# Two PSUM rings in an attention and mixture-of-experts kernel: banks shared by reader, feed-forward tiles in one slot, results by 128 tokens

## The chip, the cores and the metric

The kernel runs on one core of one Trainium2 chip. The metric is the device time of one execution in microseconds (us). The profile covers one execution; its engines are TensorE (PE, with its weight loads PEld), VectorE (DVE), ScalarE (ACT), GpSimd (POOL) and SyncE (SP, which issues nearly all DMAs).

## What is computed

The input is 8 sequences of 512 tokens with 128 channels. After a layer norm, an attention with a memory term (16 heads of width 8, keys and values shared by two heads) gives `s`, and a mixture of 8 experts, of which each token uses 2, gives `g`:

```python
xn = _layernorm(x, axis=-1)
# attention, per head n, and the memory term
scores = jnp.einsum('bsnd,btnd->bnst', q4, k4) * scale
probs = jax.nn.softmax(scores, axis=-1)
a_dot = jnp.einsum('bnst,btnd->bsnd', probs, v4)
a_mem = (num / den).reshape(B, S, QH, D_HEAD)
s = a_dot * (1.0 - w) + a_mem * w
# experts: the two best of 8, weighted by a softmax of their logits
h1 = jax.nn.gelu(jnp.einsum('bth,efh->btef', xn, w1) + b1, approximate=False)
expert_outputs = jnp.einsum('btef,ehf->bteh', h1, w2) + b2
g = _silu(mixed_output)
x = x + s * g
```

## The kernel before

Every engine has its program written out by hand, and engines wait for each other by counting semaphores. A front part makes the normed rows, queries, keys, values, the memory term and the routing, and scatters each token's normed row to two places in DRAM (`x_slots`, 64 scatters by GpSimd, line 531), sorted by expert in 20 blocks of 512 rows.

The main loop walks slots k = -11 to 257. A unit is 4 heads of one sequence (32 units); it has 8 pairs, a pair being two heads by 128 rows. In slot k the engines do for attention:
- TensorE (`scores`, lines 908 to 936) makes the scores of pair k + 11, twice 32 x 512, from which VectorE takes the row maxima (line 783, 128 x 1024), and then the turned scores of pair k (line 935), from which ScalarE makes the exponentials (line 634, 128 x 1024).
- In odd slots k = 8u - 3 TensorE turns unit u's maxima (line 943), VectorE splits them into two parts (lines 790, 792), and SP writes both into rows of the queries (line 434); `m_rows` lets slot 8u begin.
- In even slots TensorE sums probabilities times values (line 1001). ScalarE copies a unit's sums out in slot 8u + 8 (line 641), TensorE turns them in slot 8u + 9 (line 950), and VectorE divides (lines 797, 801).

Block n of the experts begins in slot 21 + 10n, its "offset 0": TensorE turns its rows (line 959) and ScalarE copies them (line 647). At offsets 2, 4, 6 and 8 TensorE makes one of four hidden tiles (line 976) and VectorE adds the bias (line 809). At offset 11 ScalarE loads a table, does the exact gelu on 128 x 2048, and loads the exponential's table again (lines 627, 628). At offset 21 (block 19: 13) TensorE makes the whole result, 16 matmuls into one bank (line 989), VectorE adds a bias (line 817), and GpSimd gates the rows and scatters them (line 543). Offset 21 of a block is offset 11 of the next, so its result stands in the slot of the next gelu. In each engine's program the work of a slot stands in the order scores or maxima, turned maxima, output, rows, hidden, sums, result, with ScalarE's gelu ahead of its exponentials.

PSUM has 8 banks of 512 f32 per partition. Once the first pairs are through, maxima use banks 0 and 1, exponentials 2 and 3, sums 4, turned maxima and outputs 5, rows 6, hidden tiles 6 and 7, results 7. TensorE therefore begins a slot only when VectorE's last maxima and ScalarE's last exponentials are both done:

```python
if i >= LEAD:
    pe.wait_ge(max_ready, i)
...
if k >= 1:
    pe.wait_ge(p_ready, k)
```

Around the loop, SP loads the keys and queries of the first four units ahead of slot -11. At slot 230 it reads the experts' rows back, and slots 240 to 255 also form silu and the product with `s`.

## Time and profile before

| | us |
|---|---|
| median of 3 runs | 732.2 |
| lowest, highest | 731.85, 734.86 |
| the profiled execution's own time | 729.14 |
| its span, first to last instruction | 727.3 |
| PE busy | 540.4 (74%) |
| DVE busy | 475.6 (65%) |
| ACT busy | 419.1 (58%) |
| POOL busy | 218.7 (30%) |

No engine is busy throughout. The page gives busy time per engine, the chain of work that ended last, and groups of instructions; the timeline gives start and length of each. A matmul group's length in the timeline is a little more than the time until TensorE goes on, since ends are modelled; the distance between two starts is the safer measure. The granted clock of TensorE was 0.881 on average; it is at one of two levels, 1.2 or 2.4 GHz, and a tall 32 x 512 matmul takes 0.50 us at the higher one and 0.79 us at the lower one in the timeline.

### The profile page before, as it was taken

What the parts mean: (1) busy time and instruction counts of PE and PEld (TensorE: products, weight loads), DVE (VectorE), ACT (ScalarE), POOL (GpSimd) and SP (SyncE); (2) the same over time, 40 slices, a digit from 0 to 9 for tenths busy, and PEclk for the clock granted to TensorE, in tenths of its full rate; (3) what the DMA queues carried; (4) which work ended last, traced back from release to release, by engine and by line L of the source; (5) the groups of instructions that cost most, each with busy time, mean ns of one, the idle gap of its engine ahead of it and who ended that gap; (6) DMA issues with size and microseconds to landing.
All of it is one profiled execution on the core that took longest, in us unless ns stands there. A gap on an engine that the chain in (4) does not pass through costs nothing.

```text
span 727.3 us, 10649 instructions
## 1 busy us (share of the span) xinstructions
PE 540.4 (74%) x3444; PEld 264.0 (36%) x3444; DVE 475.6 (65%) x768; ACT 419.1 (58%) x467; POOL 218.7 (30%) x270
## 2 busy tenths in 40 slices
PE   0847536777788878888888788888788888776674
PEld 0823211122344434443444344434443444341121
DVE  5587764667666776667656766586667666736653
ACT  2525303556577667775767567666666576635552
POOL 3427757400031133213311332032312331243234
PEclk9969755779799999999999999999999999987755
DMA  9717641123223423234232333232351323214403
GB/s 265 206 41 220 182 136 58 42 69 86 71 67 104 110 82 93 82 101 116 76 94 75 104 96 105 73 77 69 95 133 55 94 59 104 66 33 124 117 6 110
DMA packets 69796, 70.82 MB, mean 97 GB/s; under 512 B 15984, under 2 KB 49008, under 8 KB 69744
## 3 DMA queue, kind: packets, MB, share of 16 engines
q1 hardware_dynamic: 65136, 60.65, 30.5%
q0 software_dynamic: 4608, 9.51, 4.0%
q8 instruction: 28, 0.46, 0.3%
q14 instruction: 24, 0.20, 0.1%
HBM read 45.85 MB, written 23.74 MB: 96 GB/s over the span
## 4 chain that ended last, share of the span: by engine, by line
DVE 39%; PE 29%; ACT 12%; issue 11%; SPq 5%; DMA 3%; POOL 1%; ACTq 0%; DVEq 0%; POOLq 0%
DVE neg_max L783 28%; PE ps L929 14%; PE ps L1001 6%; DVE h_f L809 4%; PE ps L989 4%; ACT h_f L627 3%; ACT probs L634 2%; ACT L628 2%; ACT L627 2%; DMA k_rows<-k_split 2%; SPq L380 1%; PE ps L877 1%; SPq L388 1%; SPq L368 1%; PE ps L935 1%
## 5 line engine op out<-in xcount | busy, mean ns | idle before, releaser
L634 ACT ACTIVATE probs<-ps 128x1024 f32<-128x1024 f32 x256 | 261.8, 1023 | 248.1 <-PE ps L935 248.1
L783 DVE TENSOR_REDUCE neg_max<-ps 128x2 f32<-128x1024 f32 x256 | 312.3, 1223 | 118.5 <-PE ps L929 115.9
L929 PE MATMUL ps<-k_rot,q_stack 32*128 32x512 f32 x512 | 139.9, 543 | 132.0 <-DVE neg_max L783 105.8
L1001 PE MATMUL ps<-probs,v_pair 128*32 128x512 f32 x1024 | 158.6, 696 | 1.1 <-ACT probs L634 1.1
L929 PEld LDWEIGHTS ps<-k_rot,q_stack 32*128 32x128 f32 x512 | 52.2, 197 | 285.4 <-DVE neg_max L783 218.3
L935 PE MATMUL ps<-q_stack,k_rot 32*128 32x512 f32 x512 | 140.9, 546 | 4.0 <-ACT probs L634 3.9
L543 POOL DMA_INDIRECT y_tokens<-y_rows,y_ids x80 | 78.2, 977 | 33.5 <-issue 18.3
L976 PE MATMUL ps<-x_cols,scratch 128*128 128x256 f32 x320 | 87.3, 396 | 0.0
L989 PEld LDWEIGHTS ps<-scratch,h_f 128*128 128x128 f32 x640 | 77.8, 202 | 22.2 <-issue 22.2
L989 PE MATMUL ps<-scratch,h_f 128*128 128x128 f32 x640 | 81.6, 288 | 0.0
L552 POOL TENSOR_TENSOR att<-att,o_tmp 128x128 f32<-128x128 f32 x31 | 14.9, 480 | 193.7 <-DVE o_tmp L801 193.5
L531 POOL DMA_INDIRECT x_slots<-xn,slots x64 | 62.6, 978 | 19.6 <-issue 18.9
L817 DVE TENSOR_TENSOR y_rows<-ps,b_rows 128x512 f32<-128x512 f32 x20 | 13.8, 692 | 82.5 <-PE ps L989 77.3
L537 POOL CAST y_ids<-x_rows 128x4 uint32<-128x4 f32 x20 | 3.7, 187 | 212.1 <-DVE y_rows L817 212.1
L976 PEld LDWEIGHTS ps<-x_cols,scratch 128*128 128x128 f32 x320 | 55.0, 192 | 14.1 <-issue 9.8
L935 PEld LDWEIGHTS ps<-q_stack,k_rot 32*128 32x128 f32 x512 | 51.4, 197 | 15.4 <-ACT probs L634 13.5
L809 DVE TENSOR_TENSOR h_f<-ps,bias 128x512 f32<-128x512 f32 x80 | 54.2, 678 | 1.0 <-PE ps L976 1.0
L627 ACT ACTIVATE h_f<-h_f 128x2048 f32<-128x2048 f32 x20 | 38.2, 1910 | 0.2
L1001 PEld LDWEIGHTS ps<-probs,v_pair 128*32 128x32 f32 x1024 | 21.2, 114 | 37.0 <-issue 35.3
L627 ACT ACT_TABLE_LOAD x20 | 25.7, 1283 | 0.3
L628 ACT ACT_TABLE_LOAD x20 | 25.7, 1283 | 0.3
L950 PE MATMUL ps<-consts,pv_sb 128*128 128x128 f32 x128 | 23.3, 310 | 0.7 <-ACT pv_sb L641 0.7
(101 smaller groups left out, 388.3 us busy)
## 6 DMA issues: line engine op xcount, KB each, us to landing
scratch<-in_w_experts SPq DMA_DIRECT2D x80, 256.0 KB, 2.6
x_slots<-pads SPq DMA_DIRECT2D x20, 260.0 KB, 6.9
x_rows<-x_slots SPq DMA_DIRECT2D x20, 260.0 KB, 3.2
q_stack<-q_rows SPq DMA_DIRECT2D x128, 36.0 KB
q_rows<-q_split SPq DMA_DIRECT2D x16, 256.0 KB
b_rows<-in_b_experts SPq DMA_DIRECT2D x40, 64.0 KB, 3.5
xs<-in_x SPq DMA_DIRECT2D x8, 256.0 KB, 4.1
k_rows<-k_split SPq DMA_DIRECT2D x16, 128.0 KB
```

Of the source, the lines that this page charges most:

```text
L531: pool.indirect_dma_start(out=x_slots, out_offset=bass.IndirectOffsetOnAxis(ap=slots[:, k, t:t + 1], axis=0), in_=xn[:, t, :], in_offset=N ...
L543: pool.indirect_dma_start(out=y_tokens, out_offset=bass.IndirectOffsetOnAxis(ap=y_ids[:, n % 2, q:q + 1], axis=0), in_=y_rows[:, q, :], in ...
L627: A.activation(h, h, ACT.Gelu).then_inc(gelu_ready, 1)
L628: A.activation(warm[:, 0:1], eps[:], ACT.Exp)
L634: A.activation(probs[:, 4 * (c % 2) + j:4 * (c % 2) + j + 2, :], ps[:, 2:4, :], ACT.Exp, scale=SCALE)\
L783: V.tensor_reduce(neg_max[:, u % 2, 4 * j + c:4 * j + c + 5:4], ps[:, bank:bank + 2, :], AX.X, ALU.max, negate=True).then_inc(max_ready, 1)
L809: V.tensor_tensor(h_f32[:, n % 2, f, :].rearrange("p (h s) -> p h s", h=2), ps[:, 6 + f % 2, :].rearrange("p (h s) -> p h s", h=2), bias[: ...
L929: T.matmul(ps[:, max_bank(i) + j - j0, :], q_stack[r, u % 4, P * c:P * (c + 1)], k_rot[r, u // 2 % 3, :], start=True, stop=True).then_inc( ...
L935: T.matmul(ps[:, 2 + j - j0, :], k_rot[r, u // 2 % 3, P * c:P * (c + 1)], q_stack[r, u % 4, :], start=True, stop=True).then_inc(st_psum, 1)
L976: ins = T.matmul(ps[:, 6 + f % 2, r], w1[:, n % 2, h, P * f:P * (f + 1)], x_cols[:, r], start=True, stop=True)
L989: ins = T.matmul(ps[:, 7, r], h_f32[:, n % 2, f, r], w2[:, n % 2, q // 2, P * f:P * (f + 1)], start=(f == 0 and q == 0), stop=(f == FT - 1 ...
L1001: ins = T.matmul(ps[32 * j:32 * j + 32, 4, :], v_pair[:, u // 2 % 2, c, VW * j:VW * j + 32], probs[:, 4 * (c % 2) + j, :], start=(c == 0), ...
```

## The change

PSUM is divided by reader. VectorE's tiles of all kinds (maxima, turned maxima, outputs, hidden tiles, results) go in turn through two places of two banks (0 and 1, 2 and 3); ScalarE's (exponentials, rows) through three single banks, 4 to 6; the sums move to bank 7. `readers()` numbers all tiles in the order of the slots. TensorE waits for the reader of tile i - 2 (VectorE) or i - 3 (ScalarE). Exponentials are made per head, 128 x 512, instead of two heads at once. All four hidden tiles of a block stand at offset 1, one ahead of the slot's sums and three behind them; offset 1 is offset 11 of the block before, the slot of its gelu. The result is made in four parts of 128 tokens at offsets 12, 14, 16 and 18 (block 19: in slots 223 to 226), with one addition each on VectorE. GpSimd gates and scatters behind the last part. SP issues the keys and queries of units 2 and 3, and the third keys, behind the first maxima rows (in slots -2 and 0) instead of ahead of the loop.

```diff
 def hidden_at(k):
-    for f in range(FT):
-        n = block_at(k, 2 + 2 * f)
...
+    return block_at(k, 1)
...
 def result_at(k):
...
+    last = k - (MOE_FIRST + MOE_STEP * BLOCKS + 2)
+    if 0 <= last < 4:
+        return BLOCKS - 1, last
+    for q in range(4):
+        n = block_at(k, MOE_STEP + 2 + 2 * q)
+        if n is not None and n < BLOCKS - 1:
+            return n, q
+    return None
...
+def vector_bank(*item):
+
+    return 2 * (VECTOR[item] % 2)
+
+
+def scalar_bank(*item):
+
+    return 4 + SCALAR[item] % 3
...
-            load_keys(1)
-            for u in range(2, 4):
-                load_queries(u)
-            load_keys(2)
             for k in range(-LEAD, LAST):
+                if k == -2:
+                    load_keys(1)
+                    load_queries(2)
                 slot(k)
...
-                    act.wait_ge(st_psum, 2 * (k + 1))
...
+                    for t in (2 * k, 2 * k + 1):
+                        act.wait_ge(scalar_full, SCALAR["exp", t] + 1)
...
+                        A.activation(probs[:, t % 8, :], ps[:, scalar_bank("exp", t), :], ACT.Exp, scale=SCALE)\
+                         .then_inc(scalar_free, 1)
...
+            def free_vector(*item):
+
+                if VECTOR[item] >= 2:
+                    pe.wait_ge(vector_free, VECTOR[item] - 1)
+
+            def free_scalar(*item):
+
+                if SCALAR[item] >= 3:
+                    pe.wait_ge(scalar_free, SCALAR[item] - 2)
...
-                    if i >= LEAD:
-                        pe.wait_ge(max_ready, i)
-                    elif i >= 2:
-                        pe.wait_ge(max_ready, i - 1)
+                    free_vector("maxima", i)
...
-                    if k >= 1:
-                        pe.wait_ge(p_ready, k)
+                    free_scalar("exp", 2 * k + 1)
...
+            def result(n, q):
+
+                if q == 0:
+                    pe.wait_ge(gelu_ready, n + 1)
+                    pe.wait_ge(w2_in[n % 2], PART_IN * (n // 2 + 1))
+                free_vector("result", n, q)
                 for f in range(FT):
-                    for q in range(4):
...
+                    ins = T.matmul(ps[:, vector_bank("result", n, q), 0:DM], h_f32[:, n % 2, f, P * q:P * (q + 1)],
+                                   w2[:, n % 2, q // 2, P * f:P * (f + 1)], start=(f == 0), stop=(f == FT - 1))
+                ins.then_inc(vector_full, 1)
```

The TensorE program around one gelu slot, before. The first two lines are a block's offset 0 (scores, then rows); then the gelu slot with sums and the whole result; then offset 2 with an output and the first hidden tile, and the next two slots.

```order
L935 MATMUL ps<-q_stack,k_rot 128x512 x2
L959 MATMUL ps<-consts,x_rows 128x128 x4
L929 MATMUL ps<-k_rot,q_stack 128x512 x2
L935 MATMUL ps<-q_stack,k_rot 128x512 x2
L1001 MATMUL ps<-probs,v_pair 32x512 x4
L989 MATMUL ps<-scratch,h_f 128x128 x16
L929 MATMUL ps<-k_rot,q_stack 128x512 x2
L935 MATMUL ps<-q_stack,k_rot 128x512 x2
L950 MATMUL ps<-consts,pv_sb 128x128 x4
L976 MATMUL ps<-x_cols,scratch 128x256 x2
L929 MATMUL ps<-k_rot,q_stack 128x512 x2
L935 MATMUL ps<-q_stack,k_rot 128x512 x2
```

The same place of TensorE's program after the change (L967 and L974 are the scores, L996 the rows, L1007 hidden tiles, L1030 sums, L988 the output, L1018 a result part).

```order
L974 MATMUL ps<-q_stack,k_rot 128x512 x2
L996 MATMUL ps<-consts,x_rows 128x128 x4
L967 MATMUL ps<-k_rot,q_stack 128x512 x2
L974 MATMUL ps<-q_stack,k_rot 128x512 x2
L1007 MATMUL ps<-x_cols,scratch 128x256 x2
L1030 MATMUL ps<-probs,v_pair 32x512 x4
L1007 MATMUL ps<-x_cols,scratch 128x256 x6
L967 MATMUL ps<-k_rot,q_stack 128x512 x2
L974 MATMUL ps<-q_stack,k_rot 128x512 x2
L988 MATMUL ps<-consts,pv_sb 128x128 x4
L1018 MATMUL ps<-scratch,h_f 128x128 x4
```

The gelu slot now holds the next block's four hidden tiles, and the result of the block whose gelu it is follows in quarters.

SP's program at the start of the loop, before: the last stores of the front part, and the first of the loads that stand ahead of the first maxima rows (8 + 16 + 8 loads in all).

```order
L368 DMA q_rows<-q_split 16x8x512 x2
L372 DMA k_rows<-k_split 8x8x512 x2
L388 DMA k_rot<-k_rows 16x512
L388 DMA k_rot<-k_rows 8x512
L388 DMA k_rot<-k_rows 16x512
L388 DMA k_rot<-k_rows 8x512
```

The same place after the change.

```order
L401 DMA q_rows<-q_split 16x8x512 x2
L405 DMA k_rows<-k_split 8x8x512 x2
L467 DMA q_stack<-m_hi 4x4x128
L467 DMA q_stack<-m_lo 4x4x128
L421 DMA k_rot<-k_rows 16x512
L421 DMA k_rot<-k_rows 8x512
```

The first maxima rows now stand ahead of those 32 loads.

## Rows read from the trace of the kernel before

**Rows 1.** The page, the chain that ended last: shares by engine and line
```profile
DVE neg_max L783 28%; PE ps L929 14%; PE ps L1001 6%; DVE h_f L809 4%; PE ps L989 4%; ACT h_f L627 3%; ACT probs L634 2%; ACT L628 2%; ACT L627 2%; DMA k_rows<-k_split 2%; SPq L380 1%; PE ps L877 1%; SPq L388 1%; SPq L368 1%; PE ps L935 1%
```

**Rows 2.** Groups by form: busy us, mean ns, idle before and its releaser
```profile
L634 ACT ACTIVATE probs<-ps 128x1024 f32<-128x1024 f32 x256 | 261.8, 1023 | 248.1 <-PE ps L935 248.1
...
L641 ACT COPY pv_sb<-ps 128x512 f32<-128x512 f32 x32 | 18.7, 585 | 3.7 <-PE ps L1001 3.7
...
L801 DVE TENSOR_TENSOR o_tmp<-ps,rden 128x128 f32<-128x128 f32 x32 | 9.3, 291 | 1.1
```

**Rows 3.** Timeline, slots of the middle: start us, length us, engine, line
```profile
352.37 0.50 PE L929 MATMUL ps<-k_rot,q_stack 32*128 32x512 f32 x2 [0.81 <-ACT probs L634]
...
352.90 1.23 DVE L783 TENSOR_REDUCE neg_max<-ps 128x2 f32<-128x1024 f32 x1 [0.62 <-PE ps L929]
...
352.97 1.02 ACT L634 ACTIVATE probs<-ps 128x1024 f32<-128x1024 f32 x1 [0.75 <-PE ps L935]
...
354.19 0.50 PE L929 MATMUL ps<-k_rot,q_stack 32*128 32x512 f32 x2 [0.25 <-DVE neg_max L783]
...
354.62 1.06 PE L1001 MATMUL ps<-probs,v_pair 128*32 128x512 f32 x8
...
356.03 0.50 PE L929 MATMUL ps<-k_rot,q_stack 32*128 32x512 f32 x2 [0.34 <-DVE neg_max L783]
...
356.96 1.03 PE L976 MATMUL ps<-x_cols,scratch 128*128 128x256 f32 x4
```

**Rows 4.** Timeline of ACT, then of PE, in the gelu slot before those
```profile
346.59 1.28 ACT L627 ACT_TABLE_LOAD   x1
...
351.22 1.01 ACT L634 ACTIVATE probs<-ps 128x1024 f32<-128x1024 f32 x1
...
347.72 3.84 PE L989 MATMUL ps<-scratch,h_f 128*128 128x128 f32 x32
```

**Rows 5.** Timeline, slots at the lower clock
```profile
117.53 0.79 PE L929 MATMUL ps<-k_rot,q_stack 32*128 32x512 f32 x2
...
119.68 0.80 PE L929 MATMUL ps<-k_rot,q_stack 32*128 32x512 f32 x2 [1.34 <-DVE neg_max L783]
...
120.41 1.94 PE L1001 MATMUL ps<-probs,v_pair 128*32 128x512 f32 x8
...
122.27 0.79 PE L929 MATMUL ps<-k_rot,q_stack 32*128 32x512 f32 x2
```

**Rows 6.** Timeline, the start: first maxima rows, slot 0, last scatter
```profile
99.37 0.28 DVE L792 TENSOR_TENSOR m_lo<-ps,m_hi 16x128 fp32r<-16x128 f32 x1
...
108.85 0.56 SPq L434 DMA_DIRECT2D q_stack<-m_lo  x1
...
110.69 0.79 PE L929 MATMUL ps<-k_rot,q_stack 32*128 32x512 f32 x2 [10.69 <-DMA q_stack<-m_lo]
...
135.51 0.96 POOL L531 DMA_INDIRECT x_slots<-xn,slots  x1 [0.30 <-issue]
```

**Rows 7.** Timeline: PE's scores of slots 22, 32, 42, 52, 222 and 245
```profile
159.56 0.50 PE L929 MATMUL ps<-k_rot,q_stack 32*128 32x512 f32 x2 [0.57 <-DVE neg_max L783]
...
178.81 0.71 PE L929 MATMUL ps<-k_rot,q_stack 32*128 32x512 f32 x2 [0.75 <-DVE neg_max L783]
...
204.01 0.50 PE L929 MATMUL ps<-k_rot,q_stack 32*128 32x512 f32 x2 [0.32 <-DVE neg_max L783]
...
227.47 0.50 PE L929 MATMUL ps<-k_rot,q_stack 32*128 32x512 f32 x2 [0.74 <-DVE neg_max L783]
...
632.83 0.76 PE L929 MATMUL ps<-k_rot,q_stack 32*128 32x512 f32 x2 [1.10 <-DVE neg_max L783]
...
691.33 0.79 PE L935 MATMUL ps<-q_stack,k_rot 32*128 32x512 f32 x2
```

**Rows 8.** Waits: who waited for whom, us in total, times, longest
```profile
DVE y_rows L817 <- DMA y_tokens<-y_rows,y_ids: 5.2, 1, 5.2
```

**Rows 9.** Busy us by stretch: PE, PEld, DVE, ACT, POOL, granted clock, DMA share, GB/s
```profile
300.00:400.00 100.00, 82.77 (x583) 44.89 (x581) 65.52 (x81) 67.42 (x69) 23.17 (x31) 0.97 0.31 87
...
700.00:728.00 28.00, 16.26 (x62) 4.23 (x54) 11.05 (x15) 10.77 (x14) 12.85 (x9) 0.50 0.26 75
```

More of the change, by code:

```diff
@@ L141, in result_at @@
 def result_at(k):
-    if k == MOE_FIRST + MOE_STEP * (BLOCKS - 1) + MOE_STEP + 3:
-        return BLOCKS - 1
-    n = block_at(k, 2 * MOE_STEP + 1)
-    return n if n is not None and n < BLOCKS - 1 else None
+    last = k - (MOE_FIRST + MOE_STEP * BLOCKS + 2)
[6 more added lines that the diff above has]
+    return None
 def first_part_at(k):
@@ L173, in second_part_at, with readers @@
     return None
-def max_bank(i):
-    return 2 * (i % 2) if i < LEAD else 0
+def readers():
+    vector, scalar = {}, {}
+    for k in range(-LEAD, LAST):
+        if has_pair(k + LEAD):
+            vector["maxima", k + LEAD] = len(vector)
+        if has_pair(k):
+            for j in range(2):
+                scalar["exp", 2 * k + j] = len(scalar)
+        u = unit_at(k, -3)
+        if u is not None:
+            vector["turned maxima", u] = len(vector)
+        u = unit_at(k, 9)
+        if u is not None:
+            vector["output", u] = len(vector)
+        n = block_at(k, 0)
+        if n is not None:
+            scalar["rows", n] = len(scalar)
+        n = hidden_at(k)
+        if n is not None:
+            for f in range(FT):
+                vector["hidden", n, f] = len(vector)
+        nq = result_at(k)
+        if nq is not None:
+            vector["result", *nq] = len(vector)
+    return vector, scalar
+VECTOR, SCALAR = readers()
+def vector_bank(*item):
+    return 2 * (VECTOR[item] % 2)
+def scalar_bank(*item):
+    return 4 + SCALAR[item] % 3
 def build(nc, x, wq, wk, wv_router, mem_block, mem_weight, w_experts, b1_experts, b2_experts, consts_in, out):
@@ L420, in second_part @@
                 if n >= 2:
-                    sp.wait_ge(y_ready, n - 1)
+                    sp.wait_ge(vector_free, VECTOR["result", n - 2, 3] + 1)
                 for h in range(2):
@@ L430, in maxima_rows @@
             def maxima_rows(u):
-                sp.wait_ge(m_ready, u + 1)
+                sp.wait_ge(vector_free, VECTOR["turned maxima", u] + 1)
                 for row, part in ((24, m_hi), (25, m_lo)):
@@ L440, in slot @@
                 u = unit_at(k, 0)
-                if u is not None and u >= 1 and has_unit(u + 3):
-                    sp.wait_ge(st_psum, 16 * u)
+                if u is not None and has_unit(u + 3):
+                    if u >= 1:
+                        sp.wait_ge(scalar_full, SCALAR["exp", 16 * u - 1] + 1)
                     load_queries(u + 3)
@@ L555, in slot @@
                         pair_values(u // 2 + 2, (u + 3) // 4)
-                n = result_at(k)
-                if n is not None:
-                    result_rows(n)
+                nq = result_at(k)
+                if nq is not None and nq[1] == 3:
+                    result_rows(nq[0])
                 if FINAL <= k + 4 and (k - FINAL) % 2 == 0 and (k + 4 - FINAL) // 2 < BATCH:
@@ L1015, in slot @@
                     turn_rows(n)
-                nf = hidden_at(k)
-                if nf is not None:
-                    hidden(*nf)
+                n = hidden_at(k)
+                if n is not None:
+                    hidden(n, 0)
                 uc = sums_at(k)
@@ L1021, in slot @@
                     sums(*uc)
-                n = result_at(k)
                 if n is not None:
-                    result(n)
+                    for f in range(1, FT):
+                        hidden(n, f)
+                nq = result_at(k)
+                if nq is not None:
+                    result(*nq)
             pe.wait_ge(mem_used, BATCH)
```

155 lines of the change are left out of this document (65 added, 90 removed).

## The prediction

> **What bounds the kernel now.** I read the chain of work that ended last first [rows 1]: VectorE's maxima stand in it with 28% and TensorE's scores for them with 14%, so the two take turns. The timeline shows how [rows 3]. TensorE starts the scores at 352.37, VectorE starts reducing at 352.90 and ScalarE its exponentials at 352.97; TensorE may write again at 354.19, 1.29 after the reduction began. A slot is 0.53 + 1.29 = 1.82, in which VectorE idles 0.62 and TensorE most of the time. A second bank pair for VectorE could hide the 0.53. The busy time by stretch [rows 9] says what is behind it: in 300 to 400 us TensorE is busy for 83 of 100 us, VectorE for 66, ScalarE for 67. So TensorE's work allows at most some 17% there, if nobody ever made it wait. The slot of the gelu is bound otherwise: ScalarE's table load at 346.59, the gelu, the second load and the first exponentials last until TensorE is let go at 352.37 [rows 3, 4], and the result (3.84) fits inside.
>
> **The pieces of a slot.** At full clock TensorE needs 354.62 - 354.19 = 0.43 for the four score matmuls and about 0.99 for the sums (between 0.93, half the 122.27 - 120.41 = 1.86 of the lower clock, and the length 1.06) [rows 3, 5]. A hidden tile takes 0.96 (length 1.03 less 0.07 of modelled end), a quarter of a result 3.84/4 = 0.96 [rows 3, 4]. For an exponential on 128 x 512 no row exists. The nearest is ScalarE's copy of that size out of PSUM, 0.585 [rows 2]; half of 1.023 is 0.51, and two of them cannot be cheaper than one large one, so the bounds are 0.51 and, by doubling the distance to the copy, 0.66. I take 0.585. TensorE is let go 1.15 after the start of a 1.01 one [rows 3, 4], so 0.14 behind the end, here 0.72 after the start. The Trainium skill (ScalarE: Activation LUTs, section "What ACT_TABLE_LOAD costs") has a fixed part of 186 ns and 0.833 ns per element, 0.61 for 512; the trace's 1.023 at 1024 is near its 1.04, and with 0.61 the sum would be about 1 us longer.
>
> **A plain slot after the change.** TensorE waits for maxima two tiles back and for the exponential three tiles back, that is the first one of the slot before. From the start T: first exponential T+0.60, TensorE free to go on at T+1.32; second released at T+1.91. An odd slot is 1.32. An even slot waits for the second exponential before its sums, 0.59 + 0.99 = 1.58. A pair of slots is 2.90 where it was 356.03 - 352.37 = 3.66. VectorE needs about 1.2 per slot and no longer decides. At the lower clock the pair was 122.27 - 117.53 = 4.74 [rows 5]; afterwards the even slot stays at 2.59 (scores 0.73, sums 1.86, TensorE without a gap), and the odd one is 0.60 + 0.29 (a longer matmul) + 0.72 = 1.61, together 4.20. In odd slots with turned maxima or an output, the ring has one tile more between two pairs of maxima: the next maxima wait for the present ones, 1.82 again, 0.5 more than a plain odd slot. Two in eight slots.
>
> **A block of ten slots.** Offset 0 starts at 0. ScalarE: exponentials 0.60 to 1.77, copy of the rows to 2.36, gelu chain 351.22 - 346.59 = 4.63 to 6.99 [rows 4], next exponential released at 7.7. TensorE meanwhile: scores of the gelu slot at 1.9, first hidden tile at 2.5, sums, three more tiles, done at 2.5 + 4 x 0.96 + 0.99 = 7.3. The hidden tiles cost nothing, since ScalarE's chain hides them; without that cover they would cost 3.8. The former result slot loses its result, but ScalarE had set its length anyway. The eight slots behind are four pairs of an odd one with a quarter result and an even one. A result is one more tile in VectorE's ring, so the odd slot is 1.82 again; the even slot is 0.43 + 0.99 = 1.42. Four pairs: 13.0. Where turned maxima or an output stand in the same odd slot, the quarter has to wait for that slot's maxima: 1.82 + 0.96 = 2.78, 0.96 more, and this meets two slots of each block (2.5 in ten slots, 4 of 5 odd ones with a result). Together 7.7 + 13.0 + 1.9 = 22.6. Before, a block at full clock took 227.47 - 204.01 = 23.46 [rows 7]. **So the ring gives back, in the slots with results, most of what it wins in the plain ones: 0.86 per block.** VectorE's four small additions (0.29 each, [rows 2], for one of 0.69) fall into its idle time.
>
> **The sum, along the program.**
> - Start. The first maxima are ready at 99.65, but SP issues them behind 32 loads at 108.2, and slot 0 begins at 110.69, 1.84 after the second issue at 108.85 [rows 6]. Moved ahead: 99.67 + 0.64 for the first issue + 1.84 = 102.15. -8.5. The moved loads are 24 behind the maxima and eight or sixteen in slot 0, by rows of 0.35 us each done by about 113; slot 5 (keys and queries of unit 2) comes at 102.15 + 5 x 2.1 = 112.7 and slot 13 far later, so they should hide. Without the cover 1 to 3 us come back.
> - Slots 0 to 22: 159.56 - 110.69 = 48.9, 73% of the way from all-full (11 x 3.66 = 40.3) to all-low clock (52.1). Afterwards full 11 x 2.90 + 2.5 = 34.4, low 46.2 + 2.5 = 48.7, same share 44.8. -4.0. Bounds 0 and -8: the last of the 64 scatters starts at 135.51 and 0.96 later its rows still have to land, be loaded and be turned in slot 21, so slot 22 cannot begin before about 143 [rows 6].
> - Slots 22 to 32 (19.25, no result): four hidden tiles in slot 22 with no gelu to hide them, 5.3, then 9 plain slots, 12.9 + 1.0: 19.2. 0.
> - Slots 32 to 222: 632.83 - 178.81 = 454.0 in 19 blocks, 23.9 each, 0.44 over the full-clock block. Keeping that 0.44: 19 x 0.86 = 16.3, and I take 17, as the first block's gap behind a gelu without a result gets hidden tiles. Bounds 0 and -25 (no 0.44, and overlap of successive exponentials, which I left out).
> - Slots 222 to 245: 691.33 - 632.83 = 58.5. Afterwards the last gelu slot 5.8, four slots with results 1.82 + 2.38 + 2.78 + 2.38, nine pairs at the same mix 34.6 + 2.0: 51.8. -6.7. Bounds -2 and -13.
> - Behind slot 245 at the lower clock [rows 9]: five pairs by 0.54, with silu in between. -2.
>
> Sum -38.2. The profiled execution took 729.1, which becomes 690.9; the median stands 3.1 above it, so the forecast is **694** (732.2 - 38.2).
>
> **Rivals.**
> 1. *TensorE gets denser and its clock stays up.* Plain pairs go from 50% to 65% TensorE work. With full clock in the two plain stretches and all upper bounds: -8.5 - 8 - 25 - 13 - 5, about **672**. For it: in 300 to 400 us, with the engine busy 83%, the granted clock is 0.97, and only 0.50 at the end, where it is busy 58% of a clock half as fast [rows 9].
> 2. *The ring's order takes the gain in the blocks.* Results, turned maxima and outputs stand between maxima, and a late reader stops all that follow. The result also waits once per block for the scatter of the block before into DRAM; VectorE has waited 5.2 us for that once [rows 8]. One microsecond more per block makes the blocks as long as before: -8.5 - 4 - 4 - 2 + 1, about **715**. Against it: VectorE has a third of its time free.
> 3. *Slower.* TensorE now waits in short pieces in nearly every slot instead of one per slot, and the clock falls in the blocks. A block at the lower clock has at least ten scores by 0.73, five sums by 1.86, eight tiles by 1.92, and turns: 34 us, 11.4 more than 22.6. The 38 us are gone when 3.4 of 19 blocks' time runs low; at six blocks the time is **762**. Against it: work per block is unchanged in the same or less time. The Trainium skill (TensorE: Matmul & The Clock Gate, section "HAM oscillation — how this bites in real kernels") describes a kernel that cycles through PSUM banks and whose clock goes up and down through small pauses; by it this rival would happen, and only the run can say, since this trace has no such ring.
> 4. *It doesn't do what it says*: the first maxima rows still wait (for stores or the scatters in the same DMA engines), and loads are late for slot 5. That takes 8.5 off: about **702**, inside the range.
>
> **Chances.** Forecast with its neighbourhood, rival 4 included (682 to 708): 0.50. Rival 1: 0.19. Rival 2: 0.20. Rival 3, or a stop I don't see: 0.11, of which 0.03 within 0.5% of now. A difference under 0.5% (3.7 us) can't be told from none here. Faster 0.86, same 0.05, slower 0.09. Range 670 to 717.
>
> **What would show it.** Right: slot 0 starts near 102; plain pairs at full clock near 2.9, their odd slots ended by ScalarE, not VectorE; result slots near 1.82 and 2.78, ended by VectorE's maxima; a block 22.6 to 23; gelu slots without idle TensorE. Wrong: TensorE waiting for `m_rows` at slots 8u (turned maxima to slot 8u is now as little as 4.7 us in plain stretches, and the maxima rows took 110.69 - 99.65 less 8.5 = 2.5), VectorE waiting for `y_stored`, a granted clock under 0.9 between 200 and 620 us, or exponentials of over 0.66.

## The result, and the profile of the changed kernel

The changed kernel takes **685.0 us** (median; 681.9 to 686.5) where the kernel before takes 732.0 in the same job: a ratio of 0.936, 95% interval 0.930 to 0.941. The forecast was 694, with a range of 670 to 717. The profiled execution took 684.3 (span 682.5) against 729.1 (span 727.3). Runs of one kernel scatter by up to 3.4% here, and ratios are made only from its runs within 1.5% of its fastest (two of ten for e11, 716.4 and 720.5), so that a ratio can differ from the quotient of two medians.

The page of the changed kernel: span, busy time, TensorE's granted clock in 40 slices, the chain that ended last, and two groups (busy us, mean ns of one, idle before and what ended it).

```profile
span 682.5 us, 10883 instructions
...
PE 526.0 (77%) x3444; PEld 265.1 (39%) x3444; DVE 496.3 (73%) x828; ACT 432.0 (63%) x723; POOL 220.2 (32%) x270
...
PEclk9968957989899999999999999999999999979975
...
PE 50%; DVE 22%; POOL 9%; issue 7%; DMA 4%; SPq 4%; ACT 3%; POOLq 0%; DVEq 0%
PE ps L1030 15%; DVE neg_max L815 15%; PE ps L967 13%; PE ps L1007 10%; POOL x_slots L564 9%; PE ps L1018 9%; DMA b_rows<-in_b_experts 2%; DVE h_f L840 2%; PE ps L908 1%; ACT probs L668 1%; DVE att L870 1%; SPq L426 1%; DMA xs<-in_x 1%; DMA x_slots<-xn,slots 1%; DVE xnT L861 1%
...
L668 ACT ACTIVATE probs<-ps 128x512 f32<-128x512 f32 x512 | 277.8, 595 | 185.5 <-PE ps L974 185.1
L815 DVE TENSOR_REDUCE neg_max<-ps 128x2 f32<-128x1024 f32 x256 | 312.6, 1225 | 61.4 <-PE ps L967 52.4
```

Against [rows 1] the maxima's share of the chain falls from 28% to 15%, and TensorE now holds half of it. Two names are new: the scatters of line 564 and the biases of the second matrix (b_rows). Both come back below.

Busy time in four stretches of the changed kernel (us; busy us and instructions of each engine, granted clock, DMA share, GB/s): slots 0 to 22, the middle of the blocks, slots 222 to 245, and the rest.

```profile
101.00:143.00 42.00, 28.54 (x183) 8.91 (x183) 28.75 (x31) 24.50 (x46) 27.97 (x31) 0.78 0.36 98
300.00:400.00 100.00, 87.10 (x601) 45.86 (x597) 74.24 (x100) 73.61 (x116) 28.51 (x38) 1.00 0.35 98
601.00:645.00 44.00, 31.34 (x223) 13.13 (x222) 31.52 (x40) 30.95 (x54) 15.50 (x18) 0.92 0.36 103
645.00:682.00 37.00, 18.18 (x91) 5.43 (x91) 23.15 (x25) 17.70 (x34) 18.25 (x13) 0.68 0.25 71
```

The same view of the kernel before, for its own slots 0 to 22 and 222 to 245.

```profile
110.00:159.00 49.00, 35.24 (x183) 9.94 (x183) 28.29 (x30) 23.14 (x24) 21.26 (x24) 0.61 0.20 61
...
632.00:691.00 59.00, 42.07 (x266) 16.95 (x266) 33.63 (x40) 30.99 (x33) 19.72 (x23) 0.77 0.30 85
```

The middle answers to [rows 9]: TensorE is busy for 87.1 of 100 us instead of 83, with the clock at 1.00 instead of 0.97. In the two plain stretches the clock rose from 0.61 to 0.78 and from 0.77 to 0.92.

A pair of plain slots at full clock (timeline: start, length, engine, line, operation; in brackets the engine's idle time before it and what ended it).

```profile
630.60 0.50 PE L967 MATMUL ps<-k_rot,q_stack 32*128 32x512 f32 x2 [0.38 <-DVE neg_max L815]
...
632.03 0.50 PE L967 MATMUL ps<-k_rot,q_stack 32*128 32x512 f32 x2
...
632.57 1.23 DVE L815 TENSOR_REDUCE neg_max<-ps 128x2 f32<-128x1024 f32 x1 [0.21 <-PE ps L967]
632.61 1.09 ACT L668 ACTIVATE probs<-ps 128x512 f32<-128x512 f32 x2 [0.35 <-PE ps L974]
633.35 0.50 PE L967 MATMUL ps<-k_rot,q_stack 32*128 32x512 f32 x2 [0.81 <-ACT probs L668]
```

The even slot is 632.03 - 630.60 = 1.43, TensorE at work all through it; the odd one is 1.32 and ended by ScalarE. Together 2.75, where [rows 3] has 3.66. Two exponentials in a row take 1.09, not twice 0.595.

The same view from the end of a gelu slot: a slot with turned maxima and a result quarter.

```profile
308.66 0.50 PE L967 MATMUL ps<-k_rot,q_stack 32*128 32x512 f32 x2 [0.16 <-ACT probs L668]
...
309.20 1.23 DVE L815 TENSOR_REDUCE neg_max<-ps 128x2 f32<-128x1024 f32 x1
...
310.57 1.13 PE L1018 MATMUL ps<-scratch,h_f 128*128 128x128 f32 x8 [0.93 <-DVE neg_max L815]
...
311.63 0.50 PE L967 MATMUL ps<-k_rot,q_stack 32*128 32x512 f32 x2
```

TensorE waits 0.16 for ScalarE at the end of the gelu slot, so the hidden tiles in it fit. Then the quarter waits for the maxima, as forecast, and the slot is 2.97.

By stretch, from the first turned scores of each slot (us; "low" is the number of the 256 slots whose 32 x 512 matmuls took over 0.6). The block is the mean of the 19 stretches of ten slots from 32 to 222, called blocks 0 to 18; the last column has most of the blocks without a low slot. Each row is one execution, and in e4, e8 and e12 it is faster than the kernel's median (681.4 against 688.6, 711.3 against 718.5, 683.6 against 685.6).

| kernel | slot 0 | 0-22 | 22-32 | 32-222 | 222-245 | to end | span | low | block | at full clock |
|---|---|---|---|---|---|---|---|---|---|---|
| before | 110.69 | 48.88 | 19.25 | 454.02 | 58.49 | 35.97 | 727.3 | 46 | 23.90 | 23.4-23.6, some 24.4-24.7 |
| changed | 101.16 | 42.20 | 19.41 | 439.49 | 44.72 | 35.52 | 682.5 | 18 | 23.13 | 22.8-23.0 |
| e1 | 102.67 | 49.78 | 19.67 | 452.81 | 58.53 | 35.24 | 718.7 | 43 | 23.83 | 23.4-23.6, some 24.3-24.5 |
| e2 | 108.51 | 39.12 | 19.40 | 445.30 | 44.35 | 34.52 | 691.2 | 26 | 23.44 | 22.8-23.0 |
| e3 | 100.80 | 47.29 | 23.40 | 474.13 | 53.33 | 35.25 | 734.2 | 37 | 24.95 | 24.7-25.1 |
| e11 | 107.72 | 48.66 | 20.65 | 454.85 | 58.28 | 36.14 | 726.3 | 44 | 23.94 | 23.2-23.5 or 24.3-24.5 |
| e4 | 100.24 | 42.04 | 18.52 | 438.28 | 45.51 | 35.01 | 679.6 | 27 | 23.07 | 22.6-23.0 |
| e5 | 101.64 | 40.98 | 19.62 | 450.48 | 44.69 | 34.99 | 692.4 | 25 | 23.71 | 22.3 or 23.6 |
| e12 | 102.14 | 38.05 | 21.05 | 440.68 | 43.73 | 36.15 | 681.8 | 22 | 23.19 | 22.3 or 22.8 |
| e6 | 100.64 | 55.17 | 21.14 | 462.94 | 48.49 | 34.62 | 723.0 | 37 | 24.37 | 22.6-26.1 |
| e8 | 102.17 | 46.96 | 21.13 | 456.05 | 48.51 | 34.68 | 709.5 | 23 | 24.00 | 22.6-26.1 |
| e9 | 103.41 | 55.18 | 23.94 | 457.46 | 48.61 | 35.20 | 723.8 | 35 | 24.08 | 23.9-24.0 |
| e7 | 102.88 | 38.41 | 20.92 | 442.53 | 44.37 | 34.49 | 683.6 | 21 | 23.29 | 22.8-23.2 |
| e10 | 103.09 | 38.26 | 21.05 | 424.63 | 45.10 | 34.87 | 667.0 | 21 | 22.35 | 21.5-22.3 |

### The profile page after: what moved, and what is told of

Its sections match the earlier page's. It is cut to its first block, busy times and chain, and to the rows that moved or that the text cites. A ratio compares the mean times of both kernels' runs of the same rounds, so it can differ in the third digit from the quotient of the medians.

```text
span 682.5 us, 10883 instructions
## 1 busy us (share of the span) xinstructions
PE 526.0 (77%) x3444; PEld 265.1 (39%) x3444; DVE 496.3 (73%) x828; ACT 432.0 (63%) x723; POOL 220.2 (32%) x270
## 4 chain that ended last, share of the span: by engine, by line
PE 50%; DVE 22%; POOL 9%; issue 7%; DMA 4%; SPq 4%; ACT 3%; POOLq 0%; DVEq 0%
PE ps L1030 15%; DVE neg_max L815 15%; PE ps L967 13%; PE ps L1007 10%; POOL x_slots L564 9%; PE ps L1018 9%; DMA b_rows<-in_b_experts 2%; DVE h_f L840 2%; PE ps L908 1%; ACT probs L668 1%; DVE att L870 1%; SPq L426 1%; DMA xs<-in_x 1%; DMA x_slots<-xn,slots 1%; DVE xnT L861 1%
## 5 line engine op out<-in xcount | busy, mean ns | idle before, releaser
L668 ACT ACTIVATE probs<-ps 128x512 f32<-128x512 f32 x512 | 277.8, 595 | 185.5 <-PE ps L974 185.1
L967 PE MATMUL ps<-k_rot,q_stack 32*128 32x512 f32 x512 | 133.9, 521 | 53.4 <-DVE neg_max L815 28.2
L1030 PE MATMUL ps<-probs,v_pair 128*32 128x512 f32 x1024 | 143.3, 633 | 1.2 <-ACT probs L668 1.2
L974 PE MATMUL ps<-q_stack,k_rot 32*128 32x512 f32 x512 | 133.2, 515 | 2.1 <-ACT probs L668 2.1
L1018 PE MATMUL ps<-scratch,h_f 128*128 128x128 f32 x640 | 94.3, 292 | 32.7 <-DVE neg_max L815 26.5
L967 PEld LDWEIGHTS ps<-k_rot,q_stack 32*128 32x128 f32 x512 | 50.9, 191 | 176.4 <-issue 96.6
L1018 PEld LDWEIGHTS ps<-scratch,h_f 128*128 128x128 f32 x640 | 79.6, 195 | 54.2 <-DVE neg_max L815 35.9
L585 POOL TENSOR_TENSOR att<-att,o_tmp 128x128 f32<-128x128 f32 x31 | 14.8, 477 | 243.9 <-DVE o_tmp L834 243.8
L1007 PE MATMUL ps<-x_cols,scratch 128*128 128x256 f32 x320 | 83.2, 398 | 1.5 <-ACT x_cols L681 0.9
L1007 PEld LDWEIGHTS ps<-x_cols,scratch 128*128 128x128 f32 x320 | 55.9, 189 | 35.2 <-DVE h_f L840 23.2
L974 PEld LDWEIGHTS ps<-q_stack,k_rot 32*128 32x128 f32 x512 | 49.0, 188 | 10.5 <-ACT probs L668 9.0
L849 DVE TENSOR_TENSOR y_rows<-ps,b_rows 128x128 f32<-128x128 f32 x80 | 23.0, 287 | 38.6 <-PE ps L1018 38.1
L1030 PEld LDWEIGHTS ps<-probs,v_pair 128*32 128x32 f32 x1024 | 20.6, 110 | 35.9 <-issue 28.1
L988 PE MATMUL ps<-consts,pv_sb 128*128 128x128 f32 x128 | 21.9, 296 | 9.0 <-ACT pv_sb L675 9.0
```

The lines of the kernel that those rows point to most:

```text
L668: A.activation(probs[:, t % 8, :], ps[:, scalar_bank("exp", t), :], ACT.Exp, scale=SCALE)\
L967: ins = T.matmul(ps[:, bank + j - j0, :], q_stack[r, u % 4, P * c:P * (c + 1)], k_rot[r, u // 2 % 3, :], start=True, stop=True)
L974: T.matmul(ps[:, scalar_bank("exp", 2 * k + j - j0), :], k_rot[r, u // 2 % 3, P * c:P * (c + 1)], q_stack[r, u % 4, :], start=True, stop=T ...
L1007: ins = T.matmul(ps[:, vector_bank("hidden", n, f), r], w1[:, n % 2, h, P * f:P * (f + 1)], x_cols[:, r], start=True, stop=True)
L1018: ins = T.matmul(ps[:, vector_bank("result", n, q), 0:DM], h_f32[:, n % 2, f, P * q:P * (q + 1)], w2[:, n % 2, q // 2, P * f:P * (f + 1)], ...
L1030: ins = T.matmul(ps[32 * j:32 * j + 32, 7, :], v_pair[:, u // 2 % 2, c, VW * j:VW * j + 32], probs[:, 4 * (c % 2) + j, :], start=(c == 0), ...
```

## The experiments

All kernels but e1 and e11 start from the changed one.

### The order at the start: e1 and e2

e1 is the kernel before with the changed order of SP's loads alone; e2 is the changed kernel with the old order.

```diff
-            load_keys(1)
-            for u in range(2, 4):
-                load_queries(u)
-            load_keys(2)
             for k in range(-LEAD, LAST):
+                if k == -2:
+                    load_keys(1)
+                    load_queries(2)
```

> The kernel before with one part of the change: SP issues the loads of units 2 and 3 behind the first maxima rows. Theory A, slot 0 waits for SP's queue alone: slot 0 starts 8.5 us earlier and nothing takes it back, 732 becomes about 723.5. Theory B, the scatters of the front part hold the loop later: in this kernel slot 17 comes near 139 us even then, when the last scatter (136.5) is over, so B gives 1 to 3 us back at most: 725 to 727.

> The changed kernel with the loads back ahead of the loop. Theory A, the gains add up: 685 becomes 693.5. Theory B: in the changed kernel VectorE waits 5.05 us in slot 17 for GpSimd's first addition, which stands behind the 64 scatters, and slot 21 needs scattered rows; slot 22 cannot start before about 143 us whenever slot 0 starts. Then most of the 8.5 us are hidden: slot 22 at 143 to 145, 686 to 688.

e1 took 721.95 (before: 730.19), ratio 0.990 (0.986 to 0.993): 8.2 less, slot 0 at 102.67. e2 took 692.3, ratio 0.947 (0.941 to 0.952). So the order is worth 8 us alone, and in the changed kernel it is worth 7 of the median, but not where I had put them. Slot 0 comes 7.35 earlier than in e2, slot 22 only 4.3 (143.36 against 147.63): the rest is lost again behind the scatters. TensorE stops for 4 us ahead of slot 19 in the changed kernel and not in e2; what it waits for is shown with e7 below. The chain agrees. It is that of e2, by engine:

```profile
PE 55%; DVE 21%; SPq 8%; DMA 5%; issue 5%; ACT 4%; POOL 1%; DVEq 0%; ACTq 0%; POOLq 0%
```

POOL has 1% there and 9% in the changed kernel, all of it scatters. In the profiled executions e2 is 8.7 us behind, and nearly all that the start does not explain lies in the blocks (445.3 against 439.5). Blocks 0 and 16 take 27.5 each in e2, where the changed kernel has 25.8 and 23.8. Both contain a wait for the second matrix and its biases (b_rows), with matmuls at the low clock behind it (timeline of e2):

```profile
176.84 2.04 PE L1018 MATMUL ps<-scratch,h_f 128*128 128x128 f32 x8 [2.58 <-DMA b_rows<-in_b_experts]
...
548.75 2.05 PE L1018 MATMUL ps<-scratch,h_f 128*128 128x128 f32 x8 [2.45 <-DMA b_rows<-in_b_experts]
```

In the changed kernel these two waits are 2.11 and 1.36, and the matmuls behind them take 1.13. The wait is explained with e12. Whether the old order makes it longer or it only varies between executions isn't shown.

### One ring at a time: e3 and e11

e3 keeps VectorE's ring and gives ScalarE back its wide exponential from one pair of banks. e11 is the kernel before with exponentials per head in two banks that take turns.

```diff
-                    for t in (2 * k, 2 * k + 1):
-                        act.wait_ge(scalar_full, SCALAR["exp", t] + 1)
...
+                    t = 2 * k
+                    act.wait_ge(scalar_full, SCALAR["exp", t + 1] + 1)
...
+                    A.activation(probs[:, t % 8:t % 8 + 2, :], ps[:, 4:6, :], ACT.Exp, scale=SCALE)\
+                     .then_inc(scalar_free, 2)
```

> The changed kernel without ScalarE's ring: exponentials of two heads at once in banks 4 and 5, TensorE waits for all of the slot before; VectorE's ring stays. Ring theory: a slot is at least 0.60 + 1.15 = 1.75 by ScalarE, so a pair with a result is 3.57 instead of 3.24, the gelu slot 0.4 longer, 1.6 to 1.7 per block or 32 in all, and 0.3 in each plain slot not held by the scatters, 8: about 725. Rival, VectorE's ring alone makes the gain and two short exponentials only cost ScalarE time: 680 to 687.

The edit of e11, in the kernel before:

```diff
-                    A.activation(probs[:, 4 * (c % 2) + j:4 * (c % 2) + j + 2, :], ps[:, 2:4, :], ACT.Exp, scale=SCALE)\
+                    for t in (2 * k, 2 * k + 1):
...
+                        A.activation(probs[:, t % 8, :], ps[:, 2 + t % 2, :], ACT.Exp, scale=SCALE)\
```

> The kernel before with ScalarE's half of the change alone: exponentials per head in two rotating banks instead of one for both heads; VectorE's maxima keep their one bank pair in plain slots. Theory A (the loop of scores and maxima, 0.53 + 1.29, binds every plain slot by itself): a slot stays at 1.82 and the time within 5 us of the kernel before, 725 to 735; a second exponential per slot may add up to 0.1 in gelu slots. Theory B (ScalarE's ring carries the gain, since VectorE's ring with the wide exponential gave nothing in e3): plain pairs near 2.9 and 695 to 705 us.

e3 took 740.3 (before: 730.2), ratio 1.016 (1.011 to 1.020): slower than before by 1 to 2%. I had expected 725 and missed. e11 took 728.2 (before: 728.3), ratio 0.987 (0.980 to 0.993), as theory A said. Neither half gives more than about 1%. Both together give 5.3% without the order at the start (e2), 6.4% with it. A plain slot of e3, and then one of e11:

```profile
676.73 0.49 PE L975 MATMUL ps<-q_stack,k_rot 32*128 32x512 f32 x2
...
677.37 1.02 ACT L668 ACTIVATE probs<-ps 128x1024 f32<-128x1024 f32 x1 [0.80 <-PE ps L975]
...
678.55 0.50 PE L975 MATMUL ps<-q_stack,k_rot 32*128 32x512 f32 x2
```

```profile
667.41 0.49 PE L930 MATMUL ps<-k_rot,q_stack 32*128 32x512 f32 x2 [0.75 <-DVE neg_max L784]
...
667.97 1.23 DVE L784 TENSOR_REDUCE neg_max<-ps 128x2 f32<-128x1024 f32 x1
...
669.25 0.50 PE L930 MATMUL ps<-k_rot,q_stack 32*128 32x512 f32 x2 [0.34 <-DVE neg_max L784]
```

In e3 the slot is 0.64 to the exponential, 1.02 of it and 0.16 until TensorE goes on: 1.82. In e11 it is 0.56 to the maxima, then 1.28: 1.84. The kernel before had **two loops of nearly the same length side by side**, TensorE with VectorE and TensorE with ScalarE, and shortening one leaves the other. [rows 3] had both in it (a 1.02 exponential that starts 0.60 after the scores, and 0.14 until TensorE goes on: 1.76 to 1.82), and I read only the one that the idle time was put down to. e3's blocks are even longer than before, 24.7 to 25.1. Its results and turned tiles still stand in VectorE's ring, and no plain slot is shorter to pay for them; that this makes up the difference is argued, not measured. VectorE's ring alone in the kernel before was not run.

### Where the feed-forward tiles stand: e4

Both rings, with the hidden tiles back at offsets 2, 4, 6 and 8 and the whole result in the gelu slot.

```diff
 def hidden_at(k):
-    return block_at(k, 1)
+    for f in range(FT):
+        n = block_at(k, 2 + 2 * f)
+        if n is not None:
+            return n, f
+    return None
```

> The changed kernel (both rings, SP's order) with the feed-forward work back in its old places: hidden tiles at offsets 2, 4, 6 and 8, the whole result in the gelu slot. By the walk a hidden tile in an odd slot costs what a quarter result costs there (0.96 of TensorE, one tile of the ring), and the result of 3.84 fits under ScalarE's chain: the block stays at 22.8 to 23.1 and the time within 3 us of 685. Rival, making the hidden tiles during the activation is a gain of its own: 0.5 to 0.8 per block more, 695 to 700.

688.6 (681.4 to 695.0), ratio 0.947 (0.941 to 0.953); the changed kernel's is 0.936 (0.930 to 0.941). That is 3.6 us behind, where I had allowed 3, and the intervals just touch. The full-clock blocks are 22.6 to 23.0, as in the changed kernel. So moving the tiles into the gelu slot and cutting the result in four gives nothing that a block shows: what the gelu slot hides is paid again in the slots with quarters. A gain of up to some 4 us elsewhere is not excluded. Most of the 47 us must then come from the rings: about 7 or 8 belong to the start, and the rest is left for both rings together, by subtraction.

### Slots of 2.9: e5, e12, e6, e8, e9 and e10

Two slots in each block have a turned tile and a result quarter. e5 moves the outputs one slot on, to even slots, away from the quarters.

```diff
-                u = unit_at(k, 9)
+                u = unit_at(k, 10)
```

> The changed kernel with each unit's output (turned by TensorE, divided by VectorE, added by GpSimd) one slot later, in an even slot. Ring theory: beside a quarter result an output costs 0.96 (2.78 against 1.82), in an even slot only its own 0.49 of TensorE (0.43 + 0.49 + 0.99 = 1.91 against 1.42). One such meeting per block, 0.47 less each, 9 us in all: 676. Rival, the blocks are bound by TensorE's work or ScalarE's chain, not by the ring's order: 683 to 687.

692.2, ratio 0.948 (0.943 to 0.953): a miss by 16. Blocks of 22.3 stand beside others of 23.6. In the latter the output falls into the gelu slot, ahead of the hidden tiles in the ring; the first hidden tile then waits for the maxima behind which the output stands (timeline of e5):

```profile
189.87 0.50 PE L974 MATMUL ps<-q_stack,k_rot 32*128 32x512 f32 x2
...
190.30 0.66 PE L988 MATMUL ps<-consts,pv_sb 128*128 128x128 f32 x4
...
191.77 1.10 PE L1007 MATMUL ps<-x_cols,scratch 128*128 128x256 f32 x4 [0.81 <-DVE neg_max L815]
...
196.77 0.50 PE L967 MATMUL ps<-k_rot,q_stack 32*128 32x512 f32 x2
```

The slot is 6.9, where most gelu slots take 5.7 and this one 6.0 in the changed kernel, with the output in the slot before. e12 puts the output behind the hidden tiles (and has two o_tmp buffers, see e7).

```diff
+                if n is None:
+                    turns(k)
...
                 if n is not None:
                     for f in range(1, FT):
                         hidden(n, f)
+                    turns(k)
```

> e5 (outputs in even slots) with its fault mended: in a gelu slot the output stands behind the four hidden tiles in VectorE's ring, not ahead of them; and two o_tmp buffers. Turned maxima stay in odd slots and the lead at 11. Theory A (e5 lost in half of its blocks because the output tile held back the hidden tiles, slot 6.9 instead of 5.7): all full-clock blocks now take about 22.3 instead of 22.8, so 19 x 0.5 less than the changed kernel's 685: 674 to 677 us. Theory B (the output costs the same wherever it stands in a gelu slot): half the blocks stay at 23.6 as in e5, 688 to 692 us.

685.6, ratio 0.938 (0.927 to 0.950). No block of 23.6 is left; these slots take 6.3, the blocks 22.8, and the others at full clock 22.3 (23.2 or 23.3 with a wait that comes next). Theory A's gain in the blocks came, and the time didn't. Split by block against the changed kernel: blocks 0, 4, 8, 12 and 16 take 6.4 us more together, the other 14 take 5.2 less. What these five have is a wait that is in none of my steps. The first result quarter of block 16 in the changed kernel, then in e12 (timeline), and the group of all quarters in the changed kernel and in e4 (view by line):

```profile
541.26 1.13 PE L1018 MATMUL ps<-scratch,h_f 128*128 128x128 f32 x8 [1.36 <-DMA b_rows<-in_b_experts]
```

```profile
539.51 2.05 PE L1018 MATMUL ps<-scratch,h_f 128*128 128x128 f32 x8 [2.36 <-DMA b_rows<-in_b_experts]
```

```profile
L1018 PE MATMUL ps<-scratch,h_f 128*128 128x128 f32 x640 | 94.3, 292 | 32.7 <-DVE neg_max L815 26.5 <-DMA b_rows<-in_b_experts 4.0 <-DVE h_f L840 2.3
```

```profile
L1018 PE MATMUL ps<-scratch,h_f 128*128 128x128 f32 x640 | 76.8, 278 | 0.0
```

The change makes the result nine slots earlier (offset 12, not 21), but `second_part_at`, which says when SP loads that matrix and its biases, is as it was. In every fourth block this load is issued in the gelu slot, right behind the first matrix and ahead of the next queries and keys, and TensorE reaches the quarter first. It waits 4.0 us in all in the changed kernel, 10.9 in e5, 9.8 in e12, not at all in e4, where the result has its old place. In e12 the matmuls behind the wait run at the low clock (2.05 us where the changed kernel has 1.13), which makes the block dearer than the wait. The whole 6.4 is not accounted for in this way, and an earlier load was not tried.

e6 moves the turned maxima to even slots too, which takes a lead of 12 slots for the maxima; e8 is e6 with two o_tmp buffers.

```diff
-LEAD = 11
+LEAD = 12
...
-                u = unit_at(k, -3)
+                u = unit_at(k, -4)
```

> As the run before, and the maxima are made 12 slots ahead instead of 11 and turned in even slots 8u - 4. Ring theory: a turned tile in an even slot costs 1.82 against 1.42 plus 0.11, so 0.4 or less, against 0.96 beside a quarter result and 0.5 elsewhere; the maxima rows also get one slot more, so TensorE's waits at slots 8u (0.9 to 1 us in plain stretches) go. Another 8 to 11 us: about 666. Rival as before: 676 to 687.

> The three edits together: outputs and turned maxima in even slots, two buffers for the divided output. Their gains should add if they act in different places: about 665 if the rows hold slot 21, 661 if not. Rival, denser slots only move the wait to TensorE's own work (87 of 100 us busy in the changed kernel): not under 672.

720.3, ratio 0.986 (0.980 to 0.993), and 718.5, ratio 0.987 (0.982 to 0.993): 50 us from what I expected. TensorE was busy for 609 us in e6, where the changed kernel has 526, with the same instructions. Its slots show where (timeline of e6):

```profile
305.51 0.50 PE L967 MATMUL ps<-k_rot,q_stack 32*128 32x512 f32 x2
...
305.82 0.43 PE L974 MATMUL ps<-q_stack,k_rot 32*128 32x512 f32 x2
...
306.18 0.28 PE L981 MATMUL ps<-consts,neg_max 128*16 128x128 f32 x1
```

(L967 are the maxima's scores, L974 the turned ones, L981 the turned maxima.) The turned scores start 0.31 behind the maxima's scores; in the changed kernel they start together (630.60). The heads of a slot alternate between rows 0 to 63 and 64 to 127. With an odd lead the two pairs of scores lie in different halves of TensorE's rows, with an even one in the same. e9 tests this alone: lead 11, turned tiles where the change has them, but the maxima's heads in the other order. VectorE's program has the matching line (`j = 2 - j`), so that each maximum still lands in its place.

```diff
                     u, c, j0 = pair_at(i)
+                    j0 = 2 - j0
                     bank = vector_bank("maxima", i)
```

> The changed kernel with one difference: the maxima's scores take the two heads that use the same 32-row groups of TensorE as the turned scores of the slot (in the changed kernel they use the other two groups). Nothing else moves, and the lead stays at 11. Theory A, formed from e6 and e8 (there a lead of 12 brought both pairs onto the same groups): the four 32-row matmuls no longer run side by side and take 0.66 instead of 0.43, the turned ones start 0.33 later, and with 0.15 to 0.25 us for 256 slots the time is 720 to 750 us. Theory B: e6 and e8 lost because turned maxima in even slots or the longer lead cost something elsewhere; then this kernel takes the changed kernel's 685 within 3.

729.3 (717.0 to 741.7; before 728.3). The four runs scatter widely; the two fastest, 717.0 and 725.6, are 1.5% and 0.4% under the kernel before, where the changed kernel is 6.4% under it. So the swap costs 32 us by the fastest run and 44 by the median, most of what the change gave, and theory B's 685 is out. A plain even slot of e9, and its slots 0 to 22 in the view by window:

```profile
311.01 0.50 PE L969 MATMUL ps<-k_rot,q_stack 32*128 32x512 f32 x2
...
311.34 0.40 PE L976 MATMUL ps<-q_stack,k_rot 32*128 32x512 f32 x2
...
311.67 1.06 PE L1032 MATMUL ps<-probs,v_pair 128*32 128x512 f32 x8
...
312.67 0.50 PE L969 MATMUL ps<-k_rot,q_stack 32*128 32x512 f32 x2
```

```profile
103.00:158.00 55.00, 48.38 (x183) 15.52 (x184) 29.41 (x33) 25.10 (x47) 26.32 (x30) 0.50 0.25 74
```

Four score matmuls take 311.67 - 311.01 = 0.66, not 0.43, the slot 1.66, not 1.43, and a full-clock block 24.0, not 22.8. Slots 0 to 22 never leave the low clock and cost 13 us more. The Trainium skill (TensorE: Matmul & The Clock Gate, section "The mechanism" of its part on packing small matmuls) says that small tiles overlap in the array where their row groups differ. The trace agrees: 0.43 us with different groups, 0.66 with the same.

e10 then has everything: lead 12, turned tiles in even slots and behind the hidden tiles in gelu slots, two o_tmp buffers, and the heads swapped, so that the row groups differ again.

> The changed kernel with a lead of 12, turned maxima and outputs in even slots, the maxima's heads swapped so that the row groups of the two pairs stay apart, turned tiles in a gelu slot behind the hidden tiles in VectorE's ring, and two o_tmp buffers. Theory A (the blocks lose to turned tiles that meet a result in the same odd slot): no slot of 2.9 us is left, four score matmuls take 0.43 as in the changed kernel, a full-clock block takes about 21.9 instead of 22.8, and with 19 x 0.9 and 1 to 2 at the start the time is 665 to 670 us. Theory B (the even slots have no room either, or TensorE's clock dips take it): 680 to 690. If the row groups are not what slowed e6, it takes e6's 720.

**669.6 us**, ratio 0.918 (0.909 to 0.927), against 0.936 (0.930 to 0.941) for the changed kernel: faster than both kernels. Of its busy times (page), TensorE's is 532 us, as in the changed kernel and not as in e6:

```profile
PE 531.9 (80%) x3444; PEld 267.0 (40%) x3444; DVE 490.6 (74%) x828; ACT 432.1 (65%) x723; POOL 219.2 (33%) x270
```

and its blocks at full clock take 21.5 to 22.3, on average 22.0. No block slot besides those of the gelu is over 2.6 except where the second matrix is late in blocks 0 and 16 (3.4 to 3.7); this kernel waits 5.9 us for it in all.

### One late buffer: e7

In the changed kernel TensorE stands still ahead of slot 19, behind the output of slot 17:

```profile
136.13 0.46 POOL L585 TENSOR_TENSOR att<-att,o_tmp 128x128 f32<-128x128 f32 x1
136.69 0.29 DVE L834 TENSOR_TENSOR o_tmp<-ps,rden 128x128 f32<-128x128 f32 x1 [5.05 <-POOL att L585]
137.04 0.80 PE L967 MATMUL ps<-k_rot,q_stack 32*128 32x512 f32 x2 [4.01 <-DVE o_tmp L834]
```

(L585 is GpSimd's addition, L834 VectorE's product for the next unit.) GpSimd adds unit 0's output behind the last of its 64 scatters; unit 1's output waits for the only o_tmp buffer, and all behind it in VectorE's ring wait too. e7 has two of them.

```diff
-        o_tmp = sb("o_tmp", [P, TPB, 4, DH])
+        o_tmp = sb("o_tmp", [P, 2, TPB, 4, DH])
```

> The changed kernel with two buffers for the divided output, so that VectorE does not wait in slot 17 for GpSimd's addition behind the scatters (5.05 us in the changed kernel). If that wait is a cost of its own: 680. If the scattered rows, loaded and turned in slot 21, hold the loop anyway (last scatter 136.5, load issued at 137.5, slot 21 not before about 141): 684 to 685, with a new wait of TensorE at slot 21.

684.9, ratio 0.941 (0.936 to 0.946), as expected. Slots 0 to 22 are 3.8 shorter and slot 22 comes 2 us earlier, but 22 to 32 takes 1.5 more. The rows that the scatters bring are waited for instead, and the hidden tile behind that wait is at the low clock (timeline of e7):

```profile
140.69 0.66 PE L996 MATMUL ps<-consts,x_rows 128*128 128x128 f32 x4 [2.61 <-DMA x_rows<-x_slots]
...
142.07 2.05 PE L1007 MATMUL ps<-x_cols,scratch 128*128 128x256 f32 x4
```

## Why the prediction was right, step by step

The mechanism of the changed kernel held: odd plain slots are now ended by ScalarE (1.32, as forecast), slots with results by VectorE's maxima. What the first paragraph says of the kernel before held only in part. It reads one loop, TensorE with VectorE; e3 shows the other, TensorE with ScalarE, 1.82 as well, so that VectorE's second bank pair could not hide the 0.53 by itself. The forecast didn't suffer, since the change breaks both loops and my walk through a slot had ScalarE's release in it.

That the number came within 9 us is in part luck, since misses of both signs stand in the sum: 10.8 us too little gained in three terms (start, slots 0 to 22, slots 222 to 245), 4.2 too much in the rest. A further 2.4 come from the median, which I put 3.1 above the profiled execution and which lies 0.7 above it. By terms, forecast and then measured (changed less before, from the table):

- **Start: -8.5; measured -9.5**, about 1 of which is a front part that ended earlier (the first m_lo at 98.3, against [rows 6]). e1 gives 8.2 for the step alone. But I added it to the next term as if the two were independent, and slot 22 is held by the scatters. My bound for it ("not before about 143") met the number, 143.36, and that was luck: it was reckoned from the scattered rows, but TensorE does not wait for them in the changed kernel. What held it was the o_tmp stop ahead of slot 19. In e7, where the rows do hold the loop, slot 22 comes at 141.29. Also, the program has 16 loads behind the maxima and 16 in slot 0, not 24 and eight or sixteen. Rival 4 did not come.
- **Slots 0 to 22: -4.0; measured -6.7**, in spite of a 5 us stop for o_tmp that I had not seen. GpSimd's queue was read for SP's order only, not for who waits for its addition. What failed here was the clock: I kept its mix (73% of the way to all-low in time, 18 of 22 slots low), and 9 of 22 slots are low.
- **Slots 22 to 32: 0; measured +0.2.**
- **Blocks: -17; measured -14.5.** At full clock a block gives about 0.65 (23.5 to 22.8), not 0.86. The gelu slot and its neighbour take 7.5, not 7.7, but the slots with turned tiles and quarters take 2.91 and 2.97, not 2.78: eight matmuls of 128 x 128 take 1.06, not 0.96, and the quarter starts 1.91 after the slot's scores, not 1.82. The price of a quarter came from a row of sixteen matmuls in a row. Missing altogether was the wait for the second matrix, 4.0 us: I moved the result nine slots and did not ask when its weights are loaded.
- **Slots 222 to 245: -6.7; measured -13.8.** This is most of the 9 us between forecast and result. I used the mix of slots 0 to 22 (73%), though this stretch itself had only 12 of 23 slots low, and 1.58 for an even slot. The clock stayed up in all but 2 of the 23 slots; nine pairs are then 9 x 2.75 = 24.8, where I had 34.6. The even slot is 1.43, since the second of two exponentials in a row ends 0.1 earlier than by two full lengths; I had left that overlap out of the sum and in the bound. One exponential takes 0.595, where I had 0.585. That a length of 0.61 adds about 1 us was too little even by my own walk: two in each plain pair and three in each block make nearer 2.
- **Behind slot 245: -2; measured -0.5.** From slot 245 to slot 255 TensorE is 5.3 faster (18.4 against 23.7), with 4 of the last 10 slots low where all were, and it is given back behind them: slot 255 used to start 12.3 ahead of the end and now 17.1. The chain of before has TensorE's sums (L1001) as its last links; that of the changed kernel ends with VectorE's work on the output (start, us, what; the last two of its links):

```profile
667.23 1.75 DVE xnT L861
671.97 1.65 DVE att L870
```

  I had said who is late next for each stop but this last one.

Of the rivals, the first (the clock stays up) came true in the plain stretches only. Its reason, a denser TensorE, is not enough: e9 is denser still in slots 0 to 22 (48.4 of 55 us busy) and stays at the low clock. The second's mechanism is real in its first half (0.2 of the 0.86 per block); VectorE never waited for `y_stored`. The third did not come. TensorE does wait in short pieces in nearly every slot, and the clock in 300 to 400 us is 1.00. What I quoted of the Trainium skill there stands, to be exact, in the next section of the same page (TensorE: Matmul & The Clock Gate, section "A second HAM failure mode: psum-queue depth-cycling"), which reports it of one kernel. Here it did not happen: tiles cycle through banks 0 to 6 all the time and the clock stays up. TensorE's wait for `m_rows` in plain stretches is there, as feared, and small. Slot 7 takes 1.48 and slots 15, 231 and 239 take 1.38 to 1.42, where a plain odd slot takes 1.32 (timeline, slot 232):

```profile
627.35 0.50 PE L967 MATMUL ps<-k_rot,q_stack 32*128 32x512 f32 x2 [0.91 <-DMA q_stack<-m_lo]
```

My experiments were predicted worse than the change. Four of twelve missed by 15 to over 50 us (e3, e5, e6, e8) and e12 by about 9, and each time what failed was something that the edit touched without naming it: the second loop, the ring's order in a gelu slot, the rows of TensorE, the arrival of the second matrix. e2's 692.3 is near its theory A (693.5), but not for A's reason alone: at slot 22 only 4.3 of the 8.5 were left.

## What to carry to other kernels

Where an engine feeds two readers in lock step, time both loops from the start of a write to the next write of the same bank, also the one to which no idle time is put down; if they are nearly equal, as here, breaking one gives little or even costs, and breaking both pays. When work is moved earlier, look up when everything that it reads is loaded, and behind what its buffers come free. Before a lead or an order of heads is changed, see which rows of TensorE the matmuls beside each other use.
